# Last layer: the layer norm's moments move from VectorE to GpSimd

**Profiler page.** How to read it: one execution, slowest core, us unless ns; L and a number is a source line. 1 busy time by engine, 2 the same in 40 slices (tenths; PEclk the granted TensorE clock), 3 DMA queues, 4 the chain that set the end, 5 groups by cost and what they waited for, 6 DMA issues and landing times. The chain is left out here.

```text
span 3451.2 us, 103793 instructions
## 1 busy us (share of the span) xinstructions
PE 3148.9 (91%) x38968; PEld 2548.1 (74%) x38968; DVE 2245.4 (65%) x5367; ACT 1983.1 (57%) x3233; POOL 1221.2 (35%) x1274
## 2 busy tenths in 40 slices
PE   6999999999999999999999599997999999677776
PEld 5888888878888878888888377775888888333333
DVE  3645546546556456465455388885767677699998
ACT  3555555545555555555555255553666666588887
POOL 4524424324334234244333155552000000355555
PEclk9999999999999999999999799998999999999999
DMA  2434544355265345444443555454856562977652
GB/s 84 70 60 96 75 83 100 55 87 107 43 111 85 59 92 82 74 94 64 83 77 58 120 222 199 168 203 130 180 135 153 139 150 88 213 186 164 146 126 62
DMA packets 341900, 390.51 MB, mean 113 GB/s; under 512 B 190390, under 2 KB 298138, under 8 KB 341146
## 3 DMA queue, kind: packets, MB, share of 16 engines
q1 hardware_dynamic: 341402, 383.79, 49.9%
HBM read 220.12 MB, written 163.58 MB: 111 GB/s over the span
## 5 line engine op out<-in xcount | busy, mean ns | idle before, releaser
L631 ACT ACTIVATE c_lin<-c_ph,c_coef 128x384 f32<-128x384 f32 x1152 | 720.2, 670 | 618.4 <-PE c_ph L486 615.0
L730 DVE TENSOR_TENSOR c_s<-c_lin,c_ph 128x384 f32<-128x384 f32 x1152 | 638.4, 554 | 524.8 <-ACT c_lin L631 518.7
L500 PE MATMUL c_pv<-c_w,c_s 128*64 128x96 f32 x13824 | 659.3, 250 | 0.0
L500 PEld LDWEIGHTS c_pv<-c_w,c_s 128*64 128x64 f32 x13824 | 587.2, 137 | 96.5 <-issue 96.4
L397 POOL CAST c_x_hi<-c_xn 96x384 fp32r<-96x384 f32 x384 | 193.2, 503 | 1120.2 <-ACT c_xn L623 1116.4
L481 PE MATMUL c_ph<-c_x_hi,c_w_hi 97*128 97x384 f32 x1152 | 429.9, 373 | 10.8 <-issue 9.3
L623 ACT ACTIVATE c_xn<-c_px,c_shift,c_rstd 96x384 f32<-96x384 f32 x384 | 254.5, 663 | 272.8 <-PE c_px L469 271.0
L399 POOL TENSOR_TENSOR c_x_lo<-c_xn,c_x_hi 96x384 fp32r<-96x384 f32 x384 | 386.9, 1008 | 30.8
L486 PE MATMUL c_ph<-c_x_lo,c_w_hi 97*128 97x384 f32 x1152 | 391.2, 340 | 0.5 <-issue 0.4
L482 PE MATMUL c_ph<-c_x_hi,c_w_lo 97*128 97x384 f32 x1152 | 388.7, 337 | 0.0
L481 PEld LDWEIGHTS c_ph<-c_x_hi,c_w_hi 97*128 97x128 f32 x1152 | 217.3, 189 | 146.7 <-issue 121.8
(11 more groups left out here) (134 smaller groups left out, 5565.6 us busy)
## 6 DMA issues: line engine op xcount, KB each, us to landing
rows<-r_seg SPq DMA_DIRECT2D x64, 768.0 KB, 3.2
zt<-c_u SPq DMA_DIRECT2D x384, 96.0 KB, 2.3
c_z<-zt SPq DMA_DIRECT2D x96, 384.0 KB, 6.6
m_a<-rows SPq DMA_DIRECT2D x96, 288.0 KB, 4.9
c_xl<-in_x SPq DMA_DIRECT2D x32, 768.0 KB, 5.3
c_res<-in_x SPq DMA_DIRECT2D x96, 256.0 KB, 4.2
t<-c_res SPq DMA_DIRECT2D x96, 256.0 KB, 3.1
r_t<-t SPq DMA_DIRECT2D x32, 768.0 KB, 7.7
```

Of the source, the lines that this page charges most:

```text
L500: last = nc.tensor.matmul(pv[SIDE * half:SIDE * (half + 1), i % 2, C * j:C * (j + 1)], s[:, i % 2, m, at:at + SIDE], w2[:, m, :], start=(m ...
L631: nc.scalar.activation(lin[:, m, :], ph[:, m, 0:BN], ACT.Identity, bias=coef[:, m, 1:2], scale=coef[:, m, 2:3]).then_inc(lin_ready, 1)
L730: nc.vector.tensor_tensor(s[:, i % 2, m, :], lin[:, m, :], ph[:, m, 0:BN], ALU.mult).then_inc(h_free, 1)
```

**Starting point.**

| | before |
|---|---|
| device time, median of 3 runs (lowest to highest) | 3456.66 us (3455.32 to 3459.32) |
| the profiled execution's own time, its span | 3453.0 us, 3451.2 us |
| busy from 2940 us to the end: VectorE's seven small operations, 64 of each | 73.6 us |
| the same stretch: GpSimd's power, L1702, x64 | 109.5 us, 1711 ns each |
| the same stretch: GpSimd's residual, L1709, x128 | 165.4 us, 1293 ns each |
| 3300 to 3400 us: busy time of VectorE, ScalarE, TensorE, GpSimd | 99.28, 88.15, 74.74, 57.84 us |
| granted TensorE clock, 3100 to 3200, 3200 to 3300, 3300 to 3400 us | 1.00, 0.95, 1.00 of full speed |

**Computes.**

```python
def _ln_t(v, eps=1e-5):
    m = jnp.mean(v, axis=-1, keepdims=True)
    s = jnp.var(v, axis=-1, keepdims=True)
    return (v - m) / jnp.sqrt(s + eps)
def _qlinear(x, W, b):
    y = q_acc(jnp.einsum('bsk,nk->bsn', q_mul(x), q_mul(W)))
    return q_acc(y + q_mul(b))
def _L1_ffn_ref(x, W1, b1, W2, b2):
    h = jax.nn.relu(_qlinear(x, W1, b1))      # 96 -> 384
    return _qlinear(h, W2, b2)                # 384 -> 96
t = t + _L1_ffn_ref(_ln_t(t), ...)
```

**Patch.** VectorE's function `moments` is gone, and bias1's three instructions stand alone. GpSimd runs a `moments` of its own, nine `tensor_tensor` operations on 128x8 values in four groups, with constants held in filled tiles (0.5, 1/96 and the epsilon); it does so at the head of each even step, ahead of a residual and of the power. The buffer of statistics stays double, and its next use on VectorE waits until GpSimd has done the power of the unit before it.

```diff
-    LN_STEPS = 3
+    LN_STEPS = 4
...
+            def moments(q, n):
+
+                each, done = st[:, n % 2, :, :, :], LN_STEPS * (UNITS * q + n)
+                pool.wait_ge(stats_ready, 2 * (UNITS * q + n + 1))
+                nc.gpsimd.tensor_tensor(total[:, :], each[:, :, 0, 1], each[:, :, 1, 1], ALU.add)
+                nc.gpsimd.tensor_tensor(apart[:, :], each[:, :, 0, 1], each[:, :, 1, 1], ALU.subtract)
+                nc.gpsimd.tensor_tensor(inner[:, :], each[:, :, 0, 2], each[:, :, 1, 2], ALU.add).then_inc(ln_step, 1)
+                pool.wait_ge(ln_step, done + 1)
+
+                pool.sem_inc(begun, 1)
+                nc.gpsimd.tensor_tensor(mean[:, n % 2, :], total[:, :], half[:, :], ALU.mult)
+                nc.gpsimd.tensor_tensor(apart[:, :], apart[:, :], half[:, :], ALU.mult)
+                nc.gpsimd.tensor_tensor(within[:, :], inner[:, :], share[:, :], ALU.mult).then_inc(ln_step, 1)
+                pool.wait_ge(ln_step, done + 2)
+
+                pool.sem_inc(begun, 1)
+                nc.gpsimd.tensor_tensor(between[:, :], apart[:, :], apart[:, :], ALU.mult)
+                nc.gpsimd.tensor_tensor(within[:, :], within[:, :], eps[:, :], ALU.add).then_inc(ln_step, 1)
+                pool.wait_ge(ln_step, done + 3)
+
+                pool.sem_inc(begun, 1)
+                nc.gpsimd.tensor_tensor(var[:, n % 2, :], within[:, :], between[:, :], ALU.add).then_inc(ln_step, 1)
...
             def step(q, i, more):
 
+                ahead = i % 2 == 0 and (i // 2 + 2 < UNITS or more)
+                if ahead:
+                    moments(q, i // 2 + 2)
                 if i:
                     residual(q, i - 1)
-                if i % 2 == 0 and (i // 2 + 2 < UNITS or more):
+                if ahead:
                     root(q, i // 2 + 2)
...
@@ def stats(q, n, b): (VectorE)
                 if b == 0:
                     dve.wait_ge(o_free, UNITS * q + n + 2)
+                    dve.wait_ge(rooted, UNITS * q + n + 1)
...
@@ def normalise(q, n, b): (VectorE)
-                    dve.wait_ge(rooted, UNITS * q + n + 1)
+                    dve.wait_ge(rooted, UNITS * q + n + 3)
...
-            def bias1(q, i, between_chunks):
+            def bias1(q, i):
 
                 dve.wait_ge(m_free, NS * q + i + 2)
                 for m in range(HM):
                     ins = nc.vector.tensor_scalar(z1[:, i % 2, m, :], y1[:, i % 2, m, :], b1q[:, m:m + 1], 0.0,
                                                   ALU.add, ALU.max)
-                    if m == HM - 1:
-                        ins.then_inc(z1_ready, 1)
-                    between_chunks(m)
+                ins.then_inc(z1_ready, 1)
...
-                if b == 0 and (n + 2 < UNITS or more):
-                    moments(q, n + 2, 0)
-                bias1(q, i, between_chunks)
+                bias1(q, i)
...
             dve.wait_ge(fold, 6)
+            dve.sem_inc(rooted, 2)
```

More of the change, by code:

```diff
@@ L1587, in finish @@
         power = sb("power", [128, STATS])
+        half = sb("half", [128, STATS])
+        share = sb("share", [128, STATS])
+        eps = sb("eps", [128, STATS])
         mean = sb("mean", [128, 2, STATS])
@@ L1691, in _ @@
             nc.gpsimd.memset(power[:, :], -0.5).then_inc(set_up, 1)
+            nc.gpsimd.memset(half[:, :], 0.5).then_inc(set_up, 1)
+            nc.gpsimd.memset(share[:, :], 1.0 / C).then_inc(set_up, 1)
+            nc.gpsimd.memset(eps[:, :], EPS_LN).then_inc(set_up, 1)
             pool.sem_inc(out_ready, 2)
@@ L1695, in _ @@
                     pool.sem_inc(out_stored[u][part], 64)
-            pool.wait_ge(set_up, 1)
+            pool.wait_ge(set_up, 4)
+            def moments(q, n):
[16 more added lines that the diff above has]
+                nc.gpsimd.tensor_tensor(var[:, n % 2, :], within[:, :], between[:, :], ALU.add).then_inc(ln_step, 1)
             def root(q, n):
                 pool.wait_ge(ln_step, LN_STEPS * (UNITS * q + n + 1))
+                pool.sem_inc(begun, 1)
                 nc.gpsimd.tensor_tensor(rstd[:, n % 2, :], var[:, n % 2, :], power[:, :], ALU.pow).then_inc(rooted, 1)
@@ L1711, in step @@
             def step(q, i, more):
+                ahead = i % 2 == 0 and (i // 2 + 2 < UNITS or more)
+                if ahead:
+                    moments(q, i // 2 + 2)
                 if i:
                     residual(q, i - 1)
-                if i % 2 == 0 and (i // 2 + 2 < UNITS or more):
+                if ahead:
                     root(q, i // 2 + 2)
             for n in range(2):
+                moments(0, n)
                 root(0, n)
@@ L1877, in stats @@
                     dve.wait_ge(o_free, UNITS * q + n + 2)
+                    dve.wait_ge(rooted, UNITS * q + n + 1)
+                    dve.sem_inc(begun, 1)
                 for w_ in range(TR_W):
@@ L1880, in stats @@
                 last.then_inc(stats_ready, 1)
[L1882 to L1899, removed]
             def normalise(q, n, b):
@@ L1943, in step @@
                 n, b = i // 2, i % 2
-                def between_chunks(m):
-                    if b == 0 and m + 1 < LN_STEPS and (n + 2 < UNITS or more):
-                        moments(q, n + 2, m + 1)
-                if b == 0 and (n + 2 < UNITS or more):
-                    moments(q, n + 2, 0)
-                bias1(q, i, between_chunks)
+                bias1(q, i)
                 if n + 1 < UNITS or more:
@@ L1972, in _ @@
                     stats(0, n, b)
-                if n < 2:
-                    for k in range(LN_STEPS):
-                        moments(0, n, k)
                 if n == 1:
```

**Forecast.** A ring through ScalarE, VectorE and TensorE was to bound the last stage: 0.22 us less a 0.04 us hand-over off 7.27 gives 7.09 us, 11 us over 62 units. With 8 to 11 us off, 3447 us, range 3438 to 3457.

**After the run.** The kernel now needs 0.78% more time.

The kernel became slower: 3483.87 us (median of 6 runs, 3476.99 to 3492.05) where the kernel before takes 3457.39 us (6 runs, 3453.09 to 3459.94), a ratio of 1.0078 with a 95% interval of 1.0061 to 1.0095. The profiled execution took 3478.16 us with a span of 3476.3 us, 25.1 us more than that of before; it is one of the shorter runs of the new kernel.

A forecast was written before the change was run, and what follows sets the result against it.

The forecast's parts named there:

- The ring: Last stage: a chain of waits through ScalarE, VectorE and TensorE limits the unit, which falls from 7.27 to about 7.09 us.
- the seven small operations: VectorE's moments through the 1.40 us normalising pass: 73.6 us busy, but overlapping, so moving them relieves about 0.5 us per unit.
- The hand-over of some 0.04 us: Between ScalarE's large copy and VectorE's bias: some 0.04 us remains of the 0.22 us gap that the change takes away.
- the sum: Last-stage unit: 7.27 us less the 0.22 us gap, itself less a 0.04 us hand-over, gives about 7.09 us.
- The step that failed: GpSimd, ahead of its residual: nine small operations fit into 2.69 us idle if each takes under 0.30 us with hand-overs.
- The gap: GpSimd's idle time ahead of its residual in the kernel before, 2.69 us, meant to hold the nine small operations.
- the power's deadline: GpSimd's power, which follows the moments, was said not to be needed until the next unit.
- The way to slower that was named: GpSimd operations at 0.4 us each make its unit 7.9 us, pacing through the statistics' buffer: about 3496 us; slower's chance 0.09.

**Why the prediction was wrong.**

The kernel took 3483.87 us where 3447 us was forecast, slower by 0.78% and not faster by 0.3%. The main cause is that VectorE's 16-bit bias does not get on while GpSimd's residual addition runs, all but the residual's last 0.20 us, and that the moments push the residual into the bias of each unit's second step (the odd bias), for which the engines that set the pace all wait: its three instructions took 1.32 us instead of 0.88. With nothing changed but that residual made to wait for VectorE's cast, the kernel before took 3483.29 us, and with the residual cut to 8 of 384 columns the changed kernel took 3441.76 us.

- **The ring was right.** The forecast said that the seven small operations cost VectorE less than their busy time, and that a ring through ScalarE's large copy, VectorE's odd bias and normalising, TensorE's transposes and ScalarE's next copies limits the unit to 7.09 us, not to VectorE's 6.7. With the moments computed nowhere, most units took 7.08 to 7.14 us and the kernel 3444.97 us, 12.5 less than before, where 8 to 11 were forecast; with the residual cut to 8 columns most took 7.08 to 7.09 us. The hand-over of some 0.04 us that the sum took off measured 0.03: after the change ScalarE's large copy ends at 3208.34 and the bias starts at 3208.37.
- **The step that failed** is the sentence that GpSimd idles 2.69 us ahead of its residual, that nine small operations fit if each takes under 0.30 us, and that the power isn't needed until the next unit. They took 3.38 us, 0.38 each. An operation by itself takes about 0.2 us, but there are three hand-overs of 0.18 us, and one addition takes 1.04 us, until VectorE's second-layer bias and cast beside it are over. Without the 0.84 us that this addition takes too long, the nine would have needed 2.54 us, an estimate. The gap was also counted from the kernel before: with VectorE relieved and no moments anywhere it is 2.40 us, not 2.69. The residual starts 1.34 us after VectorE's second-layer bias began instead of 0.43.
- **That lateness was taken to be free**, because only the power's deadline was asked for. But the place of the residual decides what it meets on VectorE. Before, it ran beside the cast and the `bn_stats` (taking 1.29 us instead of 0.91), and only its last 0.20 us met the odd bias, which kept its 0.88 us. After, 0.65 us of it were left when the bias began, and the first bias instruction took 0.80 us instead of 0.35. Added to the ring this gives 7.09 + 0.44 = 7.53 us, which is the unit measured; before it was 7.27.
- **The other half of the loss is TensorE's clock**, of which the forecast only said that less would be won where it is low. Eleven units took 8.6 to 8.7 us, 1.1 above the others, which makes about 12 of the 26 us that the last stage grew by. In one of them TensorE waited 1.03 us for the normalised tokens, which came late, and in the stretch of 3 us that followed the granted clock was 0.57 of full speed; over the whole stage it was 0.94 on average, before 0.98. Such units came with the residual made late and nothing else changed (six of 8.7 us), and there were none with the moments left out or with the residual cut short, though VectorE is relieved in both. So they come with the collision. That it is the longer wait that lowers the clock is argued from the order of events and not shown, and why 11 of these units and not the others, no run shows.
- **The way to slower that was named** was a GpSimd so slow that it sets the pace, with 7.9 us a unit and 3496 us. The time is not far off, nor is the price of an operation, 0.38 us measured for 0.4; GpSimd's round is nearly full too, with 3.38 + 0.91 + 1.72 + 1.30 = 7.31 us of work in a unit of 7.53. But the path is another: VectorE waited only 0.4 us in all on a semaphore for GpSimd's power, and was held up by the residual beside its bias.

The page "SBUF — State Buffer" of the Trainium skill, section "Who interferes with whom", has the rule: VectorE in a two-port mode contends with GpSimd, and "Whoever issues first gets the shared pair for the whole instruction; the other **fully blocks**". The trace agrees for the residual (bias 0.80 us, over 0.15 us after the residual's end), except that the last 0.20 us of a residual cost the bias nothing. For the small addition of 1.04 us it agrees that one of the two is held up, but not on which: the addition's record starts 0.03 us before VectorE's. Which of VectorE's instructions run in such a mode no row shows. It does not agree for the power: that ran 1.72 us beside two bias instructions and four of the normalising, which took their usual 0.60 and 1.04 us.

**What to carry to other kernels.**

Before work goes to an engine that idles, look at what else that engine does and what it runs beside: its queue is in order, so a long instruction behind the new work moves too, and on GpSimd that can move it into a VectorE instruction that is held up beside it. Ask of each moved instruction what it meets in its new place, not only whether its result is in time. Another order doesn't settle it by itself: with the residual put ahead of the moments the kernel took 3525.22 us, as the power then came late. And read a ring of waits as a promise in both directions: 0.2 us taken out of it shortens every unit, and the 0.44 us put into it here cost nearly twice their share, as TensorE's clock fell in 11 units as well.

**What the runs showed of the hardware.**

- GpSimd's operations on 128x8 values took 0.20 us alone and 0.18 us from the end of one to the next that waits for its semaphore; beside VectorE's 16-bit bias and normalising most took 0.26 to 0.34, and one that met the second-layer bias and the cast took 1.04 us, or 0.84 with the residual ahead of the moments.
- GpSimd's residual of 128x384 values takes 0.91 us when nothing is in its way at the start, and 1.29 us when it starts beside VectorE's cast. The `bn_stats` of VectorE kept their 0.73 us for four beside it.
- A residual that was under way when VectorE's first bias instruction began held it until 0.15 us behind its own end: with 0.65 us of the residual left the instruction took 0.80 us, with 0.50 left 0.66, with 0.20 left its usual 0.35.
- It isn't only 16-bit instructions that are held up: VectorE's float32 normalising went from 1.04 to 1.51 us when the residual ran beside it.
- GpSimd's power, 1.7 us long, ran beside VectorE's bias and normalising in the kernels before and after without lengthening them (0.60 us for two, 1.04 for four). With the moments computed nowhere, 22 of the first bias instructions took 0.40 us instead of 0.35 where the power began 0.05 us behind them; what held these up, no run shows.
